# Blank rows written in attention, ScalarE's row copies between the part copies, keys loaded first in a batch, VectorE's last key part one step later

## The chip, the cores and the metric

One Trainium2 chip, one of its cores. The time is the device time of one execution in microseconds (us). Five engines of the core run their own instruction lists and meet at semaphores: TensorE (PE in the rows; its weight loads are PEld), VectorE (DVE), ScalarE (ACT), GpSimd (POOL) and SyncE (SP). SP here only issues transfers (DMAs); ScalarE and GpSimd issue some as well.

## The reference, cut to what matters

Two layers over `x` of shape 8 x 512 x 128 (8 batches, 512 tokens, 128 features). The change lies in layer 0, attention:

```python
xn = _layernorm(x)
x = x + attn(xn) + ffn(xn)            # layer 0; layer 1 follows
...
q = (x @ Wq.T + bq).reshape(b, n, H, HD)     # H = 16 heads of HD = 8
k = (x @ Wk.T + bk).reshape(b, n, H, HD)
v = (x @ Wv.T + bv).reshape(b, n, H, HD)
score = jnp.einsum('bihd,bjhd->bhij', q, k)
attn = jax.nn.softmax(score / SQRT_D, axis=-1)
o = jnp.einsum('bhij,bjhd->bihd', attn, v).reshape(b, n, f)
return o @ Wo.T + bo
...
xn = x * jax.lax.rsqrt(jnp.mean(x * x, axis=-1, keepdims=True) + eps) * ln_w   # ffn: 8 experts, the 2 best per token
logits = xn @ Wg + bg
vals, idx = jax.lax.top_k(logits, K)
```

## The kernel before, in words

The kernel runs in stages, each a block in which all engines run their own program; a stage ends when every engine has reached its end, GpSimd has cleared the stage's semaphores and all have met again.

**Preparation** (`prep`) walks over 8 chunks, one per batch of 512 tokens, as a pipeline. In the step for chunk `c`:

- VectorE normalises chunk `c + 1` (`norm`: three operations L347, L355, L363 that give `xc`, `xnS`, `xfS`), then stores the values of chunk `c` (L393), takes the rest of the keys (L399), stores the router's logits (L402) and makes the keys' last part (L406). In step 0 the moments of the last tiles and the third variance come behind that.
- TensorE transposes `xnS` and `xfS` (L427), then makes the products of queries, keys (L433), values (L437) and router (L444) from the transposed copies.
- ScalarE copies the transposed rows out of PSUM (`xnT` L267, `xfT` L271), adds the biases to queries and keys (L278) and copies the first bf16 part of each (L281); when the rests are there, it copies the second parts (L284).
- GpSimd makes the router's rows of the chunk (L318), the rest of the queries (L324) and their last part (L327). In steps 1 and 3 it first computes the scales of further chunks (`scales`, five small operations L296 to L301), for which it waits for VectorE's variance.
- SP writes the three parts of queries and keys to DRAM (L234, to `qscr` and `kscr`), in steps 1, 3 and 5 loads batch 0's keys and queries back in the form that attention wants (`load_qk`, L179 and L174), and in each step copies an eighth of the blank rows to `xs` (L242). `xs` holds the experts' token rows; a slot that no token takes stays blank. At its end SP waits until all parts and all blank rows have landed (L246).

Queries and keys are split into three bf16 parts, so the buffer `part` holds two chunks in turn; ScalarE waits with chunk `c` until the parts of chunk `c - 2` are written (L273).

**Attention** (`attention`) runs 8 batches of 16 steps `u`. In a step TensorE makes four products for the rows' maxima of a group two groups ahead (L913, `max_products`), four score products (L933) and the products with the values (L945); VectorE takes the maxima (L718); ScalarE takes the exponentials (L642). The negated maxima go through ScalarE (`neg_max`, at `u % 4 == 1`) and four small operations of GpSimd into `mrow`, and SP loads them into the rows of `QZ` (`load_max`, L554); the scores of the next group need them. From `u == 8` on the products for the maxima belong to the next batch, and wait there for all 18 loads of its keys (`KS`, 6 transfers) and queries (`QZ`, 12 transfers). SP issues in the order of its program: `load_max` for group 1, 12 transfers of queries, `load_max` for group 2, 6 transfers of keys. From batch 2 on GpSimd scatters the tokens' rows into `xs` (L610). Experts and layer 1 follow in a later stage.

Of the kernel before, what the change touches and what calls it, by code (L numbers as in the profile page):

```python
# [9 lines left out]
B, T, F, H, D = 8, 512, 128, 16, 8  # L10
# [11 lines left out]
SLOTS = 6  # L22
KROWS = SLOTS * D
# [46 lines left out]
def build(nc, a, out):  # L70
# [33 lines left out]
    with ctx:  # L104
# [76 lines left out]

        def prep(v_all, xf_tok, lg, QZ, KS, VA, s_qk):

# [3 lines left out]
            with stage() as (st, sem):  # L187
# [11 lines left out]
                part = t("part", [P, 2, 2, 3, T], BF16)  # L199
# [14 lines left out]
                s_cleared = sem("rows_cleared")  # L214
# [4 lines left out]
                s_scr = [sem(f"parts_written{p}") for p in range(2)]  # L219
                WRITES = 16 * 4  # L220

                with nc.Block() as block:
                    @block.sync
                    def _(sp):
# [4 lines left out]
                        def step(c, p, turn, edge):  # L229
# [11 lines left out]
                            part_rows = span(c, NS * CH // B)  # L241
                            sp.dma_start(xs[part_rows, :], a["blank"][part_rows, :]).then_inc(s_cleared, 16)  # L242
                        pipelined(sp, B, 2, B, 0, step)
                        for p in range(2):
                            sp.wait_ge(s_scr[p], WRITES * B // 2)
                        sp.wait_ge(s_cleared, 16 * B)  # L246

                    @block.scalar
                    def _(act):
# [12 lines left out]
                        def step(c, p, turn, edge):  # L262
                            late = edge is None or edge >= 2
# [7 lines left out]
                            nc.scalar.mul(xfT[:, p, :], ps[:, 1, :], lnw[:, 0:1]).then_inc(s_xfT, 1)  # L271
                            if late:
                                act.wait_ge(s_scr[p], turn() * WRITES)  # L273
                            for n, (s_in, s_32, s_1, s_3) in enumerate(((s_q, s_q32, s_q1, s_q3), (s_k, s_k32, s_k1, s_k3))):
# [6 lines left out]
                                nc.scalar.copy(part[:, p, n, 0, :], qk32[:, p, n, :]).then_inc(s_1, 1)  # L281
                            for n, (s_r, s_2) in enumerate(((s_qr, s_q2), (s_kr, s_k2))):
                                act.wait_ge(s_r, c + 1)
                                nc.scalar.copy(part[:, p, n, 1, :], qkr[:, n, :]).then_inc(s_2, 1)  # L284
                        pipelined(act, B, 2, 2, 2, step)
# [47 lines left out]
                    def _(dve):  # L333
# [32 lines left out]

                        dve.wait_ge(s_x[0], 16)
# [17 lines left out]
                        def step(c, p, turn, edge):  # L385
# [4 lines left out]
                            if edge is None or edge < B - 1:  # L390
                                norm(c + 1, 1 - p, second=edge == 0, late=edge is None or edge >= 1)
                            dve.wait_ge(s_v, c + 1)
# [4 lines left out]
                            if edge is None or edge >= 1:  # L397
# [7 lines left out]
                            dve.wait_ge(s_k2, c + 1)  # L405
                            nc.vector.tensor_tensor(part[:, p, 1, 2, :], qkr[:, 1, :], part[:, p, 1, 1, :],  # L406
                                                    ALU.subtract).then_inc(s_k3, 1)
# [5 lines left out]
                        pipelined(dve, B, 2, 4, 2, step)  # L413

# [34 lines left out]
        def attention(v_all, xf_tok, lg, QZ, KS, VA, s_qk, scale):  # L449
# [8 lines left out]
            with stage() as (st, sem):  # L458
# [35 lines left out]
                s_zero, s_rw = s("query_frame_zero"), s("router_weights_loaded")  # L494
# [49 lines left out]
                with nc.Block() as block:  # L544
                    @block.sync
                    def _(sp):
# [19 lines left out]
                        def step(b, p, turn, edge):  # L566
                            for g in range(G):
                                if edge == B - 1 and g == G - 1:
                                    break
                                load_max(b * 4 + (g + 1), (g + 1) % 2, (g + 1) % 4, p if g < 3 else 1 - p)  # L570
                                if g < 2 and edge != B - 1:
                                    if g == 0 and edge == 0:
                                        sp.wait_ge(s_zero, 1)
                                    if g == 0 and edge != 0:
                                        sp.wait_ge(s_sc, b * 64)
                                    load_qk(sp, QZ, KS, s_qk, b + 1, 1 - p, (g,))
# [3 lines left out]
                    def _(pool):  # L580
# [33 lines left out]
                        for b in range(B):  # L614
                            for g in range(G):
# [6 lines left out]
                                if b == 2 and g == 0:  # L622
                                    pool.wait_ge(s_placed, 1)
                                for _ in range(3):
# [10 lines left out]
                    def _(act):  # L635
# [30 lines left out]

                        def router_exp():
# [1254 lines left out]
```

## Time and profile before

| what | value |
|---|---|
| median of 3 runs | 1101.33 us (1100.93 to 1101.54) |
| the profiled execution's own time | 1101.5 us |
| its span, first to last instruction | 1099.7 us |
| busy share of the span: PE, DVE, ACT, POOL | 87%, 80%, 64%, 60% |
| preparation ends, attention starts | 93.3 us |

The span is what the rows below are counted from; 1.8 us of the profiled execution lie outside it. The busy shares are averages over stages with different limits, so a stage is read by itself. In the rows "busy" counts computing alone; the issue of a transfer is listed apart, as SPq for one on SP's queue. `[1.68 <-DMA KS<-kscr]` at a row's end says that the engine stood idle 1.68 us before it and which event ended that. Tile names carry the letter of their stage (`part_p` in preparation, `PR_a` in attention).

### The profile page before, as it was taken

To read this page: it belongs to the slowest core of one execution; us is meant where nothing else is said; L and a number is where in the kernel's file an instruction comes from. 1 tells how busy PE (TensorE), PEld (TensorE's weight loads), DVE (VectorE), ACT (ScalarE), POOL (GpSimd) and SP (SyncE) were. 2 spreads that over 40 slices of the span, in tenths; PEclk is the share of its full clock that TensorE was granted. 3 is DMA by queue.
4 is the path that set the end of the run, shared out by engine and by line. 5 is a ranking of instruction groups with operands and counts; after the bars stand their busy time and mean duration, and the time that the engine had idled before them with its cause. 6 is when DMAs were issued, how large, how long until landed. Compare 5 with 4: busy or idle time off the path is not lost. (4 is left out here: it accounts for less than half of the span.)

```text
span 1099.7 us, 16710 instructions
## 1 busy us (share of the span) xinstructions
PE 956.0 (87%) x4773; PEld 539.0 (49%) x4773; DVE 882.4 (80%) x1412; ACT 699.6 (64%) x1278; POOL 662.1 (60%) x619
## 2 busy tenths in 40 slices
PE   3675999999899999998499999999189999999994
PEld 2451223233333333332277777777056667677773
DVE  6575888987788878886389998998269999999992
ACT  4461666676667767677377777776156666767751
POOL 7761111143434444334258888886659999999894
PEclk9785899999999999999799999999689999999996
DMA  3673303040303040300344444441410111100000
GB/s 96 193 218 108 66 14 57 4 74 17 75 17 74 17 76 24 69 17 4 100 122 133 143 142 144 141 122 58 83 21 6 25 29 25 20 6 10 11 5 15
DMA packets 77802, 70.96 MB, mean 65 GB/s; under 512 B 14425, under 2 KB 68444, under 8 KB 76828
## 3 DMA queue, kind: packets, MB, share of 16 engines
q1 hardware_dynamic: 63324, 55.50, 19.6%
q0 software_dynamic: 12384, 14.04, 5.8%
q8 instruction: 35, 0.57, 0.2%
q10 hardware_dynamic: 2016, 0.50, 0.2%
q14 instruction: 43, 0.35, 0.1%
HBM read 50.86 MB, written 24.96 MB: 69 GB/s over the span
## 5 line engine op out<-in xcount | busy, mean ns | idle before, releaser
L718 DVE TENSOR_REDUCE mx_a<-ps 128x1 f32<-128x512 f32 x512 | 323.7, 682 | 75.9 <-PE ps L913 73.7
L642 ACT ACTIVATE PR_a<-ps 128x512 f32<-128x512 f32 x512 | 272.5, 601 | 110.3 <-PE ps L933 103.5
L913 PE MATMUL ps<-KS,QZ 96*128 96x512 bf16 x512 | 203.8, 400 | 23.4 <-PEq L119 11.4
L933 PE MATMUL ps<-QZ,KS 99*128 99x512 bf16 x512 | 195.4, 387 | 11.0 <-ACT PR_a L642 9.8
L156 POOL TENSOR_TENSOR mrow_a<-nm_a,unit_col 16x128 bf16<-16x128 f32 x32 | 12.4, 389 | 255.9 <-ACT nm_a L648 255.9
L1478 POOL TENSOR_TENSOR pv<-ex,qkv 128x2048 f32<-128x2048 f32 x32 | 150.6, 4708 | 11.8 <-ACT ex L1709 11.7
L913 PEld LDWEIGHTS ps<-KS,QZ 96*128 96x128 bf16 x512 | 50.3, 98 | 186.5 <-DVE mx_a L718 133.5
L945 PE MATMUL ps<-PR_a,VA 128*32 128x512 f32 x1024 | 137.3, 608 | 0.7 <-ACT PR_a L642 0.7
L1786 PE MATMUL ps<-prod,ident 128*128 128x256 f32 x512 | 114.2, 381 | 8.1 <-issue 7.5
L1146 POOL TENSOR_TENSOR w_lo_e<-raw_e,w_hi_e 128x512 fp32r<-128x512 f32 x69 | 95.4, 1394 | 40.1 <-ACT w_hi_e L1175 38.8
L1152 POOL DMA_INDIRECT ytok<-yt_e,dest_e x92 | 94.0, 1022 | 31.4 <-issue 24.1
L1786 PEld LDWEIGHTS ps<-prod,ident 128*128 128x128 f32 x512 | 96.1, 190 | 24.2 <-issue 11.6
L1242 DVE SCALAR_TENSOR_TENSOR h_e<-ps,bias_e,act_a_e 128x512 f32<-128x512 f32 x92 | 68.7, 746 | 18.4 <-ACT act_a_e L1193 17.6
L1591 DVE TENSOR_REDUCE o<-pv 128x128 f32<-128x2048 f32 x32 | 72.2, 2258 | 12.7 <-POOL pv L1478 12.7
L1279 DVE TENSOR_TENSOR h_lo_e<-h_e,h_hi_e 128x512 fp32r<-128x512 f32 x92 | 81.4, 885 | 0.0
L933 PEld LDWEIGHTS ps<-QZ,KS 99*128 99x128 bf16 x512 | 50.0, 99 | 63.2 <-ACT PR_a L642 22.9
L1293 PE MATMUL ps<-x_hi_e,w_hi_e 128*128 128x512 f32 x184 | 79.2, 431 | 0.9
L610 POOL DMA_INDIRECT xs<-xf_tok,place x64 | 62.8, 981 | 20.8 <-issue 16.2
L1294 PE MATMUL ps<-x_lo_e,w_hi_e 128*128 128x512 f32 x184 | 73.3, 398 | 0.0
L1295 PE MATMUL ps<-x_hi_e,w_lo_e 128*128 128x512 f32 x184 | 73.1, 398 | 0.0
L161 DVE TENSOR_TENSOR prod<-ps,qkv 128x1792 f32<-128x1792 f32 x32 | 63.1, 2012 | 5.3 <-ACT qkv L1688 5.2
L1193 ACT ACTIVATE act_a_e<-ps,bias_e 128x512 f32<-128x512 f32 x92 | 63.4, 690 | 2.4 <-PE ps L1295 2.3
(239 smaller groups left out, 1789.1 us busy)
## 6 DMA issues: line engine op xcount, KB each, us to landing
QZ<-qscr SPq DMA_DIRECT2D x96, 64.0 KB
xs<-in_blank SPq DMA_DIRECT2D x8, 759.0 KB, 6.3
xt_e<-xs SPq DMA_DIRECT2D x23, 264.0 KB
raw_e<-in_W1a SPq DMA_DIRECT2D x23, 256.0 KB, 2.9
raw_e<-in_W1b SPq DMA_DIRECT2D x23, 256.0 KB, 3.3
raw_e<-in_W SPq DMA_DIRECT2D x23, 256.0 KB, 3.6
x_tok<-ytok POOLq DMA_DIRECT2D x14, 256.0 KB, 5.1
qscr<-part_p SPq DMA_DIRECT2D x16, 192.0 KB, 4.0
```

Source lines behind the costliest of these rows:

```text
L642: nc.scalar.activation(PR[:, u % 2, j, :], ps[:, pos % 3, :], ACT.Exp, scale=scale).then_inc(s_pr, 1)
L718: nc.vector.reduce_max(mx[:, g % 2, col:col + 1], ps[:, max_bank(g, u, i), :], AX.X).then_inc(s_mxr, 1)
L913: nc.tensor.matmul(ps[:, max_bank(g, u, i), :], q[:, qt * P:(qt + 1) * P], kk, start=True, stop=True).then_inc(s_mxp, 1)
L933: nc.tensor.matmul(ps[:, pos % 3, :], k[:, kt * P:(kt + 1) * P], q, start=True, stop=True).then_inc(s_sc, 1)
L945: last = nc.tensor.matmul(ps[32 * j:32 * j + 32, AVB, :], VA[:, p, kt * H + 4 * j + g, at:at + 32], PR[:, u % 2, j, :], start=(g % 2 == 0 ...
L1146: nc.gpsimd.tensor_tensor(w_lo[s % NB][:, n, :], raw[s % 2][:, n, :], w_hi[s % NB][:, n, :].bitcast(FP32), ALU.subtract).then_inc(s_wlo, 1)
L1152: nc.gpsimd.indirect_dma_start(out=ytok[:, :], out_offset=bass.IndirectOffsetOnAxis(ap=dest[:, s % 4, i:i + 1], axis=0), in_=yt[:, s % 2, ...
L1279: nc.vector.tensor_tensor(h_lo[:, ft, :], h32[:, ft % 2, :], h_hi[:, ft, :].bitcast(FP32), ALU.subtract).then_inc(s_lo, 1)
L1293: nc.tensor.matmul(out, hi, m_hi, start=start, stop=False)
L1294: nc.tensor.matmul(out, hi, m_lo, start=False, stop=False)
L1478: nc.gpsimd.tensor_tensor(pv[:, k, :].rearrange("p (h d g) -> p h d g", d=D, g=H), ex[:, j % 2, k, :].rearrange("p (h g) -> p h g", g=H).u ...
L1786: last = nc.tensor.matmul(ps[:, SC, k * HH:(k + 1) * HH], ident[:, :], prod[:, j % 2, k, d * HH:(d + 1) * HH], start=d == 0, stop=d == D - 1)
```

## The change

Four edits. The blank rows are no longer copied by SP in preparation but by ScalarE in attention, at `u = 2, 6, 10, 14` of batches 0 and 1, and GpSimd waits for them before its first scatter; SP no longer waits for its writes at preparation's end, and the buffer `part` and the semaphores of its writes live on into attention, where SP waits for them before its first load of keys. In preparation ScalarE copies the transposed rows of chunk `c + 1` between the first and the second part copies of chunk `c`. VectorE makes the keys' last part one step later, behind the normalisation. In a batch SP issues the six transfers of the keys first.

```diff
         def prep(...):
...
-                            part_rows = span(c, NS * CH // B)
-                            sp.dma_start(xs[part_rows, :], a["blank"][part_rows, :]).then_inc(s_cleared, 16)
                         pipelined(sp, B, 2, B, 0, step)
-                        for p in range(2):
-                            sp.wait_ge(s_scr[p], WRITES * B // 2)
-                        sp.wait_ge(s_cleared, 16 * B)
...
-                        def step(c, p, turn, edge):
-                            late = edge is None or edge >= 2
+                        def rows_T(c, p, late):
                             act.wait_ge(s_tn, c + 1)
...
+                        def step(c, p, turn, edge):
+                            late = edge is None or edge >= 2
                             if late:
                                 act.wait_ge(s_scr[p], turn() * WRITES)
...
                                 nc.scalar.copy(part[:, p, n, 0, :], qk32[:, p, n, :]).then_inc(s_1, 1)
+                            if edge is None or edge < B - 1:
+                                rows_T(c + 1, 1 - p, edge is None or edge >= 1)
                             for n, (s_r, s_2) in enumerate(((s_qr, s_q2), (s_kr, s_k2))):
                                 act.wait_ge(s_r, c + 1)
                                 nc.scalar.copy(part[:, p, n, 1, :], qkr[:, n, :]).then_inc(s_2, 1)
+                        rows_T(0, 0, False)
                         pipelined(act, B, 2, 2, 2, step)
...
+                        def last_key_part(c, p):
+                            dve.wait_ge(s_k2, c + 1)
+                            nc.vector.tensor_tensor(part[:, p, 1, 2, :], qkr[:, 1, :], part[:, p, 1, 1, :],
+                                                    ALU.subtract).then_inc(s_k3, 1)
...
                                 norm(c + 1, 1 - p, second=edge == 0, late=edge is None or edge >= 1)
+                            if edge is None or edge >= 1:
+                                last_key_part(c - 1, 1 - p)
                             dve.wait_ge(s_v, c + 1)
...
-                            dve.wait_ge(s_k2, c + 1)
-                            nc.vector.tensor_tensor(part[:, p, 1, 2, :], qkr[:, 1, :], part[:, p, 1, 1, :],
-                                                    ALU.subtract).then_inc(s_k3, 1)
...
+                        last_key_part(B - 1, 1)
...
         def attention(...):
...
+                                if g == 0 and edge != B - 1:
+                                    if edge == 0:
+                                        for half in range(2):
+                                            sp.wait_ge(s_scr[half], WRITES * B // 2)
+                                    if edge != 0:
+                                        sp.wait_ge(s_sc, b * 64)
+                                    load_qk(sp, QZ, KS, s_qk, b + 1, 1 - p, (1,))
                                 load_max(b * 4 + (g + 1), (g + 1) % 2, (g + 1) % 4, p if g < 3 else 1 - p)
-                                if g < 2 and edge != B - 1:
-                                    if g == 0 and edge == 0:
+                                if g == 0 and edge != B - 1:
+                                    if edge == 0:
                                         sp.wait_ge(s_zero, 1)
-                                    if g == 0 and edge != 0:
-                                        sp.wait_ge(s_sc, b * 64)
-                                    load_qk(sp, QZ, KS, s_qk, b + 1, 1 - p, (g,))
+                                    load_qk(sp, QZ, KS, s_qk, b + 1, 1 - p, (0,))
...
                                     pool.wait_ge(s_placed, 1)
+                                    pool.wait_ge(s_cleared, 16 * 8)
...
+                        def blank_rows(n):
+                            rows = span(n, NS * CH // 8)
+                            act.dma_start(xs[rows, :], a["blank"][rows, :]).then_inc(s_cleared, 16)
...
+                                if edge in (0, 1) and u % 4 == 2:
+                                    blank_rows(4 * edge + u // 4)
```

**ScalarE in preparation.** Before, from the biases of chunk 0 (L278) to those of chunk 1; `xnT` and `xfT` are the copies of the transposed rows, `part_p` the bf16 parts:

```order
L278 ACTIVATE qk_p<-ps,bqk_p 128x512
L281 CAST part_p<-qk_p 128x512
L278 ACTIVATE qk_p<-ps,bqk_p 128x512
L281 CAST part_p<-qk_p 128x512
L284 CAST part_p<-qkr_p 128x512 x2
L267 COPY xnT_p<-ps 128x512
L271 ACTIVATE xfT_p<-ps,lnw 128x512
L278 ACTIVATE qk_p<-ps,bqk_p 128x512
```

The same place of the changed kernel (its lines are L272, L275, L280, L258, L262 in place of L278, L281, L284, L267, L271):

```order
L272 ACTIVATE qk_p<-ps,bqk_p 128x512
L275 CAST part<-qk_p 128x512
L272 ACTIVATE qk_p<-ps,bqk_p 128x512
L275 CAST part<-qk_p 128x512
L258 COPY xnT_p<-ps 128x512
L262 ACTIVATE xfT_p<-ps,lnw 128x512
L280 CAST part<-qkr_p 128x512 x2
L272 ACTIVATE qk_p<-ps,bqk_p 128x512
```

The two copies for chunk 1 stand ahead of the second part copies of chunk 0, which wait for the rests from GpSimd and VectorE.

**SP in attention.** Before, the issues of batch 0 behind the last weight load; `QZ<-mrow_a` is a `load_max`:

```order
L564 DMA w_a<-in_w_down 128x352
L554 DMA QZ<-mrow_a 1x16x128 x3
L174 DMA QZ<-qscr 8x8x512 x12
L554 DMA QZ<-mrow_a 1x16x128 x3
L179 DMA KS<-kscr 24x4096
L179 DMA KS<-kscr 16x4096
L179 DMA KS<-kscr 8x4096
```

The same place of the changed kernel:

```order
L566 DMA w_a<-in_w_down 128x352
L180 DMA KS<-kscr 24x4096
L180 DMA KS<-kscr 16x4096
L180 DMA KS<-kscr 8x4096
L180 DMA KS<-kscr 24x4096
L180 DMA KS<-kscr 16x4096
L180 DMA KS<-kscr 8x4096
L556 DMA QZ<-mrow_a 1x16x128 x3
L175 DMA QZ<-qscr 8x8x512 x12
L556 DMA QZ<-mrow_a 1x16x128 x9
```

The six transfers of keys stand ahead of the first `load_max` instead of behind the second; the queries keep their place and are now the last of the 18 loads.

**ScalarE in attention.** In the changed kernel, batch 0 from its first steps on; `nm_a` is `neg_max`, `PR_a` an exponential, `xs<-in_blank` an eighth of the blank rows (759 KB):

```order
L656 ACTIVATE nm_a<-ps 16x128
L650 ACTIVATE PR_a<-ps 128x512 x4
L677 DMA xs<-in_blank 16x12144
L650 ACTIVATE PR_a<-ps 128x512 x12
L656 ACTIVATE nm_a<-ps 16x128
L650 ACTIVATE PR_a<-ps 128x512 x4
L677 DMA xs<-in_blank 16x12144
```

Before, the same exponentials and `neg_max` follow one another without the two transfers; now each stands four exponentials behind a `neg_max`.

## Rows read from the trace of the kernel before

**Rows 1.** Busy time by stretch: us; PE, PEld, DVE, ACT, POOL; clock, DMA, GB/s.
```profile
350.00:415.00 65.00, 61.38 (x355) 20.69 (x354) 52.57 (x87) 45.20 (x90) 24.90 (x37) 1.00 0.24 47
```

**Rows 2.** Waits of the first 94 us: total, times, longest (us).
```profile
PE ps L433 <- ACT xnT_p L267: 17.2, 7, 6.2
```

**Rows 3.** Timeline, end of preparation: start, us, engine, line [idle before].
```profile
84.78 1.49 SPq L234 DMA_DIRECT2D kscr<-part_p  x2
...
86.31 0.61 SPq L242 DMA_DIRECT2D xs<-in_blank  x1
...
93.32 1.01 PE L913 MATMUL ps<-KS,QZ 96*128 96x512 bf16 x2 [11.43 <-PEq L119]
```

**Rows 4.** Waits of SP's queue.
```profile
SPq L246 <- DMA xs<-in_blank: 5.3, 1, 5.3
```

**Rows 5.** Timeline of GpSimd in preparation.
```profile
35.02 1.15 POOL L324 TENSOR_TENSOR qkr_p<-qk_p,part_p 128x512 f32<-128x512 f32 x1
...
36.90 1.15 POOL L327 TENSOR_TENSOR part_p<-qkr_p,part_p 128x512 bf16<-128x512 f32 x1 [0.73 <-ACT part_p L284]
...
41.45 1.16 POOL L324 TENSOR_TENSOR qkr_p<-qk_p,part_p 128x512 f32<-128x512 f32 x1 [1.95 <-ACT part_p L281]
...
44.75 2.71 POOL L296 TENSOR_TENSOR small_p<-small_p 128x12 f32<-128x12 f32 x1
...
52.52 1.60 POOL L324 TENSOR_TENSOR qkr_p<-qk_p,part_p 128x512 f32<-128x512 f32 x1
...
79.76 1.16 POOL L324 TENSOR_TENSOR qkr_p<-qk_p,part_p 128x512 f32<-128x512 f32 x1 [3.51 <-ACT part_p L281]
```

**Rows 6.** Timeline of ScalarE: row copies of chunks 5 and 6.
```profile
62.27 0.58 ACT L267 COPY xnT_p<-ps 128x512 f32<-128x512 f32 x1
...
68.30 0.58 ACT L267 COPY xnT_p<-ps 128x512 f32<-128x512 f32 x1
```

**Rows 7.** Timeline of VectorE: last key part of chunk 0.
```profile
24.45 1.20 DVE L406 TENSOR_TENSOR part_p<-qkr_p,part_p 128x512 bf16<-128x512 f32 x1 [0.58 <-ACT part_p L284]
```

**Rows 8.** Durations by line: min, median, max ns.
```profile
L318 POOL TENSOR_TENSOR xf_tok<-xnS_p,small_p x8: 1035/1486/1490, 20.6 to 74.8; 128x512 f32<-128x512 f32 x8
...
L347 DVE TENSOR_TENSOR xc_p<-x_tok,small_p x8: 674/1108/1524, 7.7 to 69.5; 128x512 f32<-128x512 f32 x8
```

**Rows 9.** Key parts' writes by tile: time to landing.
```profile
DMA to landing us min/median/max: 3.0/4.2/5.3
```

**Rows 10.** SP's issues in attention, first batch.
```profile
121.00 9.11 SPq L174 DMA_DIRECT2D QZ<-qscr  x12
...
131.53 1.83 SPq L554 DMA_DIRECT2D QZ<-mrow_a  x3
...
133.41 2.38 SPq L179 DMA_DIRECT2D KS<-kscr  x6
```

**Rows 11.** TensorE's wait in the first batch.
```profile
142.27 0.39 PE L913 MATMUL ps<-KS,QZ 96*128 96x512 bf16 x1 [1.68 <-DMA KS<-kscr]
```

**Rows 12.** By line, attention: TensorE's idle time at L913.
```profile
  DMA KS<-kscr: 14.9, 8
```

**Rows 13.** Timeline of ScalarE: copies of the two output halves, batches 3, 4.
```profile
298.71 0.58 ACT L659 COPY OA_a<-ps 128x512 f32<-128x512 f32 x1 [0.81 <-PE ps L945]
...
327.49 0.58 ACT L659 COPY OA_a<-ps 128x512 f32<-128x512 f32 x1 [0.89 <-PE ps L945]
...
352.99 0.58 ACT L659 COPY OA_a<-ps 128x512 f32<-128x512 f32 x1 [0.82 <-PE ps L945]
...
377.96 0.58 ACT L659 COPY OA_a<-ps 128x512 f32<-128x512 f32 x1 [0.91 <-PE ps L945]
```

**Rows 14.** Blank rows' issue and landing by line.
```profile
L242 SPq DMA_DIRECT2D xs<-in_blank x8: 558/612/1135, 27.9 to 86.3; - x8
...
DMA to landing us min/median/max: 5.1/6.3/7.5
```

**Rows 15.** Timeline of ScalarE: one step of a batch.
```profile
122.20 2.06 ACT L642 ACTIVATE PR_a<-ps 128x512 f32<-128x512 f32 x4 [0.83 <-PE ps L933]
```

More of the change, by code:

```diff
@@ L22 @@
 SLOTS = 6
+WRITES = 16 * 4
 KROWS = SLOTS * D
@@ L180, in load_qk, with prep @@
                             row += rows
-        def prep(v_all, xf_tok, lg, QZ, KS, VA, s_qk):
+        def prep(v_all, xf_tok, lg, part, QZ, KS, VA, s_qk, s_scr):
             with stage() as (st, sem):
@@ L198, in prep @@
                 qkr = t("qkr", [P, 2, T])
-                part = t("part", [P, 2, 2, 3, T], BF16)
                 bv = t("bv", [P, F])
@@ L213, in prep @@
                 s_xnT, s_xfT, s_rows = sem("xnT_ready"), sem("xfT_ready"), sem("xf_rows_kept")
-                s_cleared = sem("rows_cleared")
                 s_q, s_k, s_v, s_lg = sem("q_product"), sem("k_product"), sem("v_product"), sem("router_product")
@@ L218, in prep @@
                 s_q3, s_k3, s_vs, s_lgs = sem("q_part3"), sem("k_part3"), sem("v_stored"), sem("logits_stored")
-                s_scr = [sem(f"parts_written{p}") for p in range(2)]
-                WRITES = 16 * 4
                 with nc.Block() as block:
@@ L447, in _, with attention @@
                         pipelined(pe, B, 2, 2, 2, step)
-        def attention(v_all, xf_tok, lg, QZ, KS, VA, s_qk, scale):
+        def attention(v_all, xf_tok, lg, QZ, KS, VA, s_qk, s_scr, scale):
             with stage() as (st, sem):
@@ L493, in attention @@
                 s_w, s_xb = s("wo_loaded"), s("bias_added")
-                s_zero, s_rw = s("query_frame_zero"), s("router_weights_loaded")
+                s_zero, s_rw, s_cleared = s("query_frame_zero"), s("router_weights_loaded"), s("rows_cleared")
                 s_gate, s_gap, s_gexp, s_chosen = s("router_step"), s("router_gap"), s("router_exp"), s("experts_chosen")
@@ L1832, in build @@
             s_qk = [v_stack.enter_context(nc.semaphore(f"qk_loaded{p}")) for p in range(2)]
+            s_scr = [v_stack.enter_context(nc.semaphore(f"parts_written{p}")) for p in range(2)]
             xf_tok = sb("xf_tok", [P, NT, XW], FP32, v_stack)
@@ L1835, in build @@
             lg = sb("lg", [P, NT, E], FP32, v_stack)
+            part = sb("part", [P, 2, 2, 3, T], BF16, v_stack)
             QZ = sb("QZ", [P, 2, 8, 2, T], BF16, v_stack)
@@ L1838, in build @@
             VA = sb("VA", [P, 2, TT * H, VW], FP32, v_stack)
-            prep(v_all, xf_tok, lg, QZ, KS, VA, s_qk)
-            attention(v_all, xf_tok, lg, QZ, KS, VA, s_qk, 1.0 / F ** 0.5)
+            prep(v_all, xf_tok, lg, part, QZ, KS, VA, s_qk, s_scr)
+            attention(v_all, xf_tok, lg, QZ, KS, VA, s_qk, s_scr, 1.0 / F ** 0.5)
         with stage() as (st, sem):
```

## The prediction

> **What bounds the kernel now.** I first read the busy time by stretch, since the page's shares average stages with different limits. In the middle of attention TensorE is busy 61.4 of 65 us and VectorE 52.6 [rows 1]: TensorE sets the pace there, and what it stands idle for is lost one for one. Preparation, the first 93 us, has no such engine, so there I read the waits: TensorE stood 17.2 us, seven times, before the first product of a chunk, waiting for ScalarE's copy of the transposed rows [rows 2]. That copy stands behind the second part copies, which wait for GpSimd's rest; so the chunks hardly overlap. Then the end of preparation: SP issues its last write of parts at 84.78 to 86.27 and its last blank rows at 86.31 to 86.92, waits 5.3 us for these to land, and attention's first product comes at 93.32 [rows 3, 4]. In attention I looked for TensorE's idle time by what ended it: 14.9 us at eight places were ended by the loads of the next batch's keys, the weight loads' idle time counted in [rows 12]. Experts and layer 1 come in a later stage behind a meeting of all engines; a microsecond won ahead of it is one at the end.
>
> **The tail of preparation.** Without the blank rows SP's last act is the key write. From its end, 86.27, to the end of the wait, 92.22, lie 5.95 us; the other 1.1 us up to 93.32 are the engines' meeting and stay [rows 3, 4]. So 5.95 us go, whatever else happens. The written parts need not land before attention starts, for SP asks for them only ahead of its load of batch 1's keys, which stands behind the weight loads; they then have had far more than the 5.3 us of the slowest landing [rows 9].
>
> **The steps of preparation.** I follow GpSimd's query rest (L324), through which every chunk goes. Before, it started at 35.02 for chunk 1, 41.45 for chunk 2, 52.52 for chunk 3 and 79.76 for chunk 7 [rows 5].
> - Chunk 1 waits for the third scales, these for VectorE's variance, and that stood behind the last key part of chunk 0 (0.58 us of waiting and 1.20 of work [rows 7]). That part moves behind the next normalisation, so the variance is about 1.7 us earlier: 33.3.
> - Chunk 2. The row copies and products now come while ScalarE would wait for GpSimd anyway. What is left is GpSimd's own string: L324 1.15, its wait for the part copy 0.73, L327 1.15 [rows 5], L318 1.49 [rows 8], so 37.8; with one VectorE operation of 0.7 in the way (next paragraph) 38.5. That is 2.9 us won.
> - Chunk 3: the fourth scales stand on GpSimd from 44.75 to chunk 3's L318 [rows 5], and nothing shortens them. From 41.45 to 52.52 are 11.1 us, of which I take 0.2 off: 49.4, still 3.1 won.
> - Chunks 4 to 7: four steps. Before they took 27.2 us, the quickest step 6.03 (the row copies at 62.27 and 68.30 [rows 6]). I take 6.2 each, 24.8, so 74.2 in place of 79.76.
> - From there GpSimd needs 1.16 + 0.73 + 1.15 up to the last query part at 77.2; SP's four writes take 1.3 and 1.5 us; they end at 80.0 in place of 86.27. **The steps give 6.3 us, with the tail 12.2**, and attention starts near 81.1.
>
> Why not less than 6.2 a step? VectorE and GpSimd hinder each other: L347 takes 674 ns at best and up to 1524, and L318 1035 and up to 1490 [rows 8]. A step holds five such VectorE operations and three of GpSimd, which one after another would be 5 x 0.69 + 1.04 + 1.15 + 1.15 = 6.8 us; the quickest step, 6.03, lies a little under that, so most of them exclude each other. The Trainium skill (SBUF — State Buffer, section "SBUF: two separate sides") says that a VectorE instruction with two SBUF inputs and a GpSimd instruction that reads SBUF lock each other out for a whole instruction. The doubled durations agree. Taken strictly it makes four steps of 6.8, and the end 2.4 us later. It speaks against the change, which packs more of these operations together; I stay with the measured 6.03 and a little.
>
> The key part's delay has a price of its own: the part buffer is free again only when the write has landed, and ScalarE waits for that two chunks later. VectorE 0.9, SP's second issue 0.65, landing 4.2 [rows 9], then a step of ScalarE of about 4.8: 10.6 us for two steps, less than 12.4. It binds only from a landing of 6.0 on, and without the blank rows in the same queue landings should be shorter than the 3.0 to 5.3 seen.
>
> **Keys first.** Before, SP issued the queries from 121.00 to 130.11, then a load of maxima rows, then the keys from 133.41 to 135.79 [rows 10]; TensorE stood 1.68 us until 142.27, 6.5 us after the last issue [rows 11]. After, the keys are issued a dozen microseconds earlier, ahead of a load that waits for GpSimd, and the last loads are the queries, still out by 130.1. Landing in 4.2 to 6.5 us [rows 9, 11], they are there at 134.3 to 136.6, when TensorE asks at 142.27 - 1.68 = 140.59. The wait goes. What it is worth I take from ScalarE's copies of the output halves, eight steps apart: 28.78 us in batch 3 and 24.97 in batch 4, the shortest [rows 13]. Over batches 1 to 6 (12 copies, four of them shown) the excess over 24.97 adds up to 8.9 us; batch 0 brings at most its 1.68, of which I count 1.2, as VectorE has router work there. **10.1 us.** Bounds: nothing if the queries come late instead; 14.9 if all idle time counted [rows 12].
>
> The load of maxima rows for group 1 now stands behind six key issues of 2.38 us. In batch 0 these fit between the weight loads and the time when GpSimd's rows are ready; later the keys go out once the batch before has issued its last scores, a step or more ahead. I count nothing; the cover is that step, about 3 us.
>
> **Blank rows on ScalarE.** Eight issues of 0.56 to 1.14 us, median 0.61 [rows 14], if ScalarE's queue is as quick as SP's. A step of four exponentials is 2.06 us with 0.83 us idle [rows 15], so the median is hidden; at the longest 0.3 us stick out, 2.4 us for eight. Then the transfers: 759 KB each, 5.1 to 7.5 us to landing [rows 14]. Each is issued one step behind `neg_max`, just when SP issues the three small loads of maxima rows for the next group. TensorE needs those about 4.1 us after their issue (133.36, and one step of some 3 us ahead of 140.59 [rows 10, 11]). If they wait for the whole blank transfer they come 6.3 - 4.1 = 2.2 us late, 18 us for eight; if they slip between, nothing. I take 2 us in all, near the lower end, since the small loads are issued first or side by side with the blank rows. Here the Trainium skill (DMA: Bandwidth & Descriptors, section "Issuing engines are not separate DMA queues") speaks against the change: transfers from different engines run on the same 16 DMA engines and interleave, so another queue saves only issue time. No row of before shows two such queues at once in attention.
>
> **Sum.** 1099.7 - 12.2 - 10.1 + 2 = 1079.4 us of span, with 1.8 outside it 1081.2; the median of the runs is 0.2 below the profiled execution, so **1081 us**.
>
> **The rivals.**
> - *The steps stay slow*: the port or the part buffer takes what the row copies give. Left are the tail 5.95, the variance 1.7 and the keys 10.1, less 2: 1085.6. For it speaks that the quickest step is nearly full; against it that the other steps took longer. With strict exclusion, 6.8 a step, it is 1083.6; the Trainium skill's rule above would have it so.
> - *The steps go at ScalarE's own pace*, eight instructions of about 0.6 us (0.58 the row copy [rows 6]), 4.8 us: four times 1.4 less, 1075. For it: what excludes is not the whole instruction.
> - *The queries are the new wait*: the keys bring nothing, 1091. It needs them to land 10.5 us after issue; against it stand 6.5 us for the keys, which are as many bytes.
> - *Slower*: the blank rows hold up the maxima rows in batches 0 and 1 by their longest landing, 7.5 - 4.1 = 3.4 us, eight times, 27 us: 1106. It decides from 3.1 us each on, where it eats the 22.3 won and 2.2 more. The Trainium skill's second rule above points this way, and gives no size.
> - *Nothing comes of it*: an end later than attention hides all. A stage behind a meeting of all engines leaves no room for that.
>
> **How the numbers follow.** About 0.2%, 2.2 us, is what a measurement of this kernel can tell from no change. Forecast 0.57; slow steps 0.15; quick steps 0.12; queries 0.08; slower 0.05; nothing 0.03. The likeliest is 1081; its neighbours reach from 1075 to 1091, and with the blank rows' cost between 0 and a few microseconds 1073 to 1090 leaves out no more than 2 in 10. Faster 0.92, same 0.03, slower 0.05.
>
> **What would show it.** Right: attention's first product near 81; no SP wait for blank rows at preparation's end; TensorE's wait for ScalarE's row copies, 17.2 us before, down to a few; row copies 6 to 6.5 us apart from chunk 4 on; no wait of L913 for a load; eight steps between the halves at 25 us in every batch; no wait of the scores for maxima rows. Wrong: ScalarE waiting for written parts in preparation, idle time of L913 ended by a query load, score products waiting for `mrow` in batches 0 and 1, or exponentials held up by an issue of over 1 us.

## The result and the profile after

The changed kernel takes 1081.6 us (median of four runs, 1079.52 to 1082.66) where the kernel before took 1101.43 beside it: a ratio of 0.983, 95% interval 0.9805 to 0.9856. The forecast was 1081. The profiled execution has a span of 1080.8 us.

The parts of the span: attention's first product comes at 80.05 us (before: 93.32), the last copy of an output half starts at 506.82 (before: 527.18), and behind that copy lie 573.98 us (before: 572.52). So preparation gave 13.27 us and attention 7.09, and 1.46 were lost again behind it. That last number isn't the change's: in the twelve profiles below that stage lasts from 569.3 to 576.0 us.

The busy time of the stretch of [rows 1] (us, then PE, PEld, DVE, ACT, POOL, clock, DMA share, GB/s):

```profile
350.00:415.00 65.00, 62.74 (x361) 20.67 (x361) 53.55 (x89) 46.70 (x93) 26.57 (x41) 1.00 0.28 53
```

TensorE is busy 1.4 us longer of the same 65. The waits of the first 94 us, in answer to [rows 2], and a new one:

```profile
PE ps L435 <- ACT xnT_p L258: 7.5, 5, 2.2
...
ACT qk_p L272 <- DMA kscr<-part: 5.0, 3, 2.6
```

TensorE's wait for row copies fell from 17.2 to 7.5 us. ScalarE now waits for written parts, which the text had named as a sign against it. The end of preparation in the timeline, in answer to [rows 3] (the wait of [rows 4] has no counterpart):

```profile
77.44 1.38 SPq L231 DMA_DIRECT2D kscr<-part  x2
...
80.05 1.98 PE L927 MATMUL ps<-KS,QZ 96*128 96x512 bf16 x4 [6.98 <-PEq L120]
```

From the end of the last key write, 78.82, to the first product are 1.2 us. GpSimd's query rests (L321 here) of chunks 1, 2, 3 and 7, as in [rows 5]:

```profile
33.92 1.59 POOL L321 TENSOR_TENSOR qkr_p<-qk_p,part 128x512 f32<-128x512 f32 x1
39.21 1.69 POOL L321 TENSOR_TENSOR qkr_p<-qk_p,part 128x512 f32<-128x512 f32 x1
50.12 1.60 POOL L321 TENSOR_TENSOR qkr_p<-qk_p,part 128x512 f32<-128x512 f32 x1
...
73.08 1.15 POOL L321 TENSOR_TENSOR qkr_p<-qk_p,part 128x512 f32<-128x512 f32 x1
```

Forecast were 33.3, 38.5, 49.4 and 74.2: each early one 0.6 to 0.7 late, the last one 1.1 early. In attention no max product (L927) waits for a load any more; what is left of loads on TensorE's side are the maxima rows:

```profile
PE ps L947 <- DMA QZ<-mrow_a: 1.1, 2, 0.8
...
PEld ps L947 <- DMA QZ<-mrow_a: 3.6, 6, 1.1
```

The copies of the output halves of batches 3 and 4, in answer to [rows 13], stand 24.96 and 24.98 us apart, where they stood 28.78 and 24.97:

```profile
284.15 0.59 ACT L667 COPY OA_a<-ps 128x512 f32<-128x512 f32 x1 [0.81 <-PE ps L959]
309.11 0.59 ACT L667 COPY OA_a<-ps 128x512 f32<-128x512 f32 x1 [0.89 <-PE ps L959]
334.60 0.59 ACT L667 COPY OA_a<-ps 128x512 f32<-128x512 f32 x1 [0.81 <-PE ps L959]
359.58 0.59 ACT L667 COPY OA_a<-ps 128x512 f32<-128x512 f32 x1 [0.90 <-PE ps L959]
```

And the blank rows on ScalarE's queue, by line, as in [rows 14]: 0.50 us to issue where SP took 0.61, and 4.9 us to land where it was 6.3.

```profile
L677 ACTq DMA_DIRECT2D xs<-in_blank x8: 496/497/600, 107.1 to 199.7; - x8
...
DMA to landing us min/median/max: 4.7/4.9/6.0
```

### The profile page after: what moved, and what is told of

The parts are those of the page before. It is cut to its first block and busy times, and to the rows that moved or that the text cites. A ratio compares the mean times of both kernels' runs of the same rounds, so it can differ in the third digit from the quotient of the medians.

```text
span 1080.8 us, 16712 instructions
## 1 busy us (share of the span) xinstructions
PE 955.3 (88%) x4773; PEld 538.7 (50%) x4773; DVE 885.6 (82%) x1412; ACT 699.5 (65%) x1278; POOL 664.4 (61%) x619
## 3 DMA queue, kind: packets, MB, share of 16 engines
HBM read 50.86 MB, written 24.96 MB: 70 GB/s over the span
## 5 line engine op out<-in xcount | busy, mean ns | idle before, releaser
L927 PE MATMUL ps<-KS,QZ 96*128 96x512 bf16 x512 | 203.0, 399 | 12.8 <-PEq L120 7.0
L959 PE MATMUL ps<-PR_a,VA 128*32 128x512 f32 x1024 | 137.7, 610 | 0.7 <-ACT PR_a L650 0.7
L927 PEld LDWEIGHTS ps<-KS,QZ 96*128 96x128 bf16 x512 | 50.2, 98 | 175.4 <-DVE mx_a L732 133.5
```

The lines of the kernel that those rows point to most:

```text
L927: nc.tensor.matmul(ps[:, max_bank(g, u, i), :], q[:, qt * P:(qt + 1) * P], kk, start=True, stop=True).then_inc(s_mxp, 1)
L959: last = nc.tensor.matmul(ps[32 * j:32 * j + 32, AVB, :], VA[:, p, kt * H + 4 * j + g, at:at + 32], PR[:, u % 2, j, :], start=(g % 2 == 0 ...
```

## The experiments

Theory: preparation was a chain that the row copies' late place held together; the blank rows cost their tail alone; the keys' order removed a real wait of TensorE; the blank rows are nearly free in attention. The rivals give preparation's gain to the blank rows' traffic or to the key part. Each kernel is the changed kernel with the edit shown. "First product" is attention's first max product in the timeline; "attention" runs from there to the start of the last copy of an output half; "behind" is the rest of the span. The four kernels of each letter ran together on one chip, with the kernel before between them; ratios are to that.

| kernel | median us | ratio, 95% interval | first product | attention | behind |
|---|---|---|---|---|---|
| before | 1101.43 | | 93.32 | 433.86 | 572.52 |
| changed | 1081.60 | 0.9831 (0.9805, 0.9856) | 80.05 | 426.77 | 573.98 |
| e1 queries first | 1095.76 | 0.9955 (0.9933, 0.9976) | 80.33 | 439.43 | 576.04 |
| e2 blanks in preparation | 1089.53 | 0.9908 (0.9885, 0.9932) | 89.97 | 423.99 | 571.24 |
| e3 row copies back | 1083.22 | 0.9849 (0.9824, 0.9874) | 82.82 | 426.33 | 570.45 |
| e4 key part back | 1090.42 | 0.9911 (0.9888, 0.9933) | 88.41 | 425.90 | 573.59 |
| f1 control | 1080.36 | 0.9825 (0.9801, 0.9849) | 80.10 | 426.06 | 572.34 |
| f2 both back | 1085.34 | 0.9874 (0.9853, 0.9896) | 86.43 | 429.14 | 572.83 |
| f3 four part buffers | 1081.69 | 0.9841 (0.9819, 0.9863) | 79.29 | 428.19 | 572.22 |
| f4 blanks at step 0 | 1082.22 | 0.9846 (0.9824, 0.9869) | 80.28 | 425.16 | 573.16 |
| g1 f3, queries early | 1079.71 | 0.9815 (0.9789, 0.9840) | 79.42 | 427.87 | 569.31 |
| g2 g1 and f4 | 1079.81 | 0.9813 (0.9790, 0.9836) | 78.04 | 425.59 | 572.97 |
| g3 key copy first | 1086.06 | 0.9858 (0.9834, 0.9882) | 84.17 | 427.30 | 573.33 |
| g4 blanks not waited for | 1082.03 | 0.9841 (0.9813, 0.9868) | 84.08 | 424.12 | 571.80 |

First product, attention and "behind" are read from one profiled execution of each kernel. The first product is the sharpest: four kernels with the same preparation have it at 80.05, 80.10, 80.28 and 80.33, but two others (g1 and g2) are 1.4 us apart, so a difference of 2 us counts and one of 0.5 doesn't. Attention is sharp to a microsecond or two, the stage behind it only to several. f2's profiled execution is its longest, 1090.33 us, and its attention is 3 us longer than the control's.

**e1.** The loads of attention in the old order.

```diff
-    load_qk(..., b + 1, 1 - p, (1,))      # keys
     load_max(b * 4 + (g + 1), ...)
-    load_qk(..., b + 1, 1 - p, (0,))      # queries
+    if g < 2: load_qk(..., b + 1, 1 - p, (g,))
```

> The changed kernel with one part undone: in attention SP loads maxima rows, then the next batch's queries, and the keys only after the next maxima rows, as before the change. Row copies, key part and blank rows stay changed. Theory (the keys' order removed TensorE's wait, worth what the eight-step intervals of batches 1 to 6 lost, 8.4 us): the wait of the max products for the keys is back with some 13 to 15 us of idle time, the intervals of batches 1 to 6 scatter between 25 and 29 us again, attention is 8 to 9 us longer, the time about 1090 against 1081.6. Rival (TensorE only swaps that wait for another one, and attention became shorter because the blank rows no longer stand in its start): intervals stay at 25.0, the time within 2 us of 1081.6.

The wait is back; by waits of TensorE before a product, where before had 9.3, 5 times, 2.8 at the longest (with the weight loads' share, as [rows 12] counts, 22.6 for 14.9):

```profile
PE ps L924 <- DMA KS<-kscr: 12.8, 7, 3.9
```

Attention is 13.4 us longer than the control's, more than the 8 to 9 expected. The theory's direction holds and its size doesn't: the late keys cost more than they did before the change, where attention was 433.86. Most of it lies in the two batches that now have the blank rows: their intervals are 31.2 and 30.7 us (before 28.2 and 25.3, control 27.3 and 25.3). That the blank rows cause it isn't shown. Part of it is the granted clock. The windows around the longest of these waits, 3.87 us until 190.00:

```profile
184.00:190.00 6.00, 2.13 (x13) 0.37 (x12) 2.88 (x7) 2.48 (x5) 0.00 (x0) 0.83 0.51 87
190.00:194.00 4.00, 4.00 (x15) 1.08 (x15) 2.08 (x3) 1.94 (x4) 1.09 (x3) 0.50 0.00 0
```

After standing idle TensorE ran the next 4 us at 0.50, the lower of its two levels (1.2 of 2.4 GHz), so this wait cost more than its own length. Without blank rows in either, e2's attention against that of before gives the order of the loads alone: 433.86 - 423.99 = 9.9 us.

**e2.** The blank rows in SP's queue in preparation, and waited for.

```diff
+    sp.dma_start(xs[part_rows, :], a["blank"][part_rows, :]).then_inc(s_cleared, 16)   # each SP step
...
+    sp.wait_ge(s_cleared, 16 * B)         # end of preparation
-    blank_rows(4 * edge + u // 4)         # ScalarE, attention
```

> The changed kernel with the blank rows back on SP in preparation, one write a step behind the key write, and waited for at preparation's end; attention issues none. Theory (the blank rows cost their tail, 5.95 us, and nothing else, and are nearly free in attention): attention's first product 6 us later, near 86, the steps of chunks 4 to 7 still 5.4 to 6.9 us, attention's length within 0.5 us of 426.8, the time 1087 to 1088. Rival A (their traffic also slowed the part writes, so that ScalarE waits longer for written parts): first product at 88 or later, time 1089 or more. Rival B (on ScalarE they cost a good part of what they cost in preparation): attention 2 us or more shorter, time 1085 or less.

The first product comes 9.9 us later: rival A's number, not the theory's 6. GpSimd's last query rest is at 76.12 in place of 73.08, so about 3 us are lost in the steps, and all of it in one: from chunk 5's rest to chunk 6's it takes 9.90 us where it took 6.88, and there ScalarE waits 5.3 us for written parts (9.5 in all, where it was 5.0). In attention the blank rows cost 426.06 - 423.99 = 2.1 us by the control, 2.8 by the first profile of the changed kernel: not "nearly free", but what was counted for them.

**g4.** As e2, but the end of preparation doesn't wait; GpSimd waits for the blank rows before its first scatter.

```diff
-    sp.wait_ge(s_cleared, 16 * B)
```

> The changed kernel with the blank rows in SP's queue in preparation as in e2, but nobody waits for them at its end; GpSimd waits for them before the first scatter, as in the changed kernel. Theory (of the 9.9 us that e2 lost in preparation 3.0 are slower steps, since the part writes land later among 759 KB of blank rows a step, and 6.9 are the last issue and the wait): first product at 83 to 84.5, attention 423.5 to 425 us long, so the last output copy 0.5 to 2.5 us later than the control's 506.16. Rival (the blank rows still on their way hold up attention's first loads): attention 426 or longer.

All within the theory's numbers; the last copy of an output half is 2.0 us later than the control's. The wait alone is 89.97 - 84.08 = 5.9 us (0.4 of it is already there at GpSimd's last query rest, 76.12 against 75.71), and the other 4 us of e2 come from the blank rows' place in SP's queue: 2.5 in the steps, 1.5 behind the last rest. By time g4 is only 1.7 us behind the control's median, on another chip, since its attention is as short as e2's.

**e3 and e4.** One of the two moves undone.

```diff
 e3, ScalarE:
-    rows_T(c + 1, 1 - p, ...)             # between the part copies
+    rows_T(c, p, late)                    # first in its own step
 e4, VectorE:
-    last_key_part(c - 1, 1 - p)           # behind the next normalisation
+    last_key_part(c, p)                   # behind the logits of its own step
```

> The changed kernel with ScalarE's two row copies back at the start of their own step, behind the second part copies of the chunk before. Theory (the row copies' place made the chunks overlap; steps gained 7.3 us, of which 1.7 are the earlier variance): TensorE's wait for the row copies rises from 7.5 us to about 17, the first product comes 5 to 6 us later than 80.05, the time is 1086.5 to 1088. Rival (the steps became quicker because the blank rows left SP's queue and the key part moved): first product within 2 us of 80, the time 1081 to 1084.

> The changed kernel with VectorE's last key part back at the end of its own step, behind the router logits. Theory (its delay is worth only the earlier variance, 1.7 us at chunk 1, and nothing in the later steps): first product 1 to 2 us later, the time 1082.5 to 1083.5. Rival A (the delay costs more in the loop of the part buffer, since ScalarE waited 5.0 us for written parts, than the variance gives): that wait falls to 1 us or less and the first product comes 1 to 3 us earlier, time 1079 to 1081. Rival B (without the delay VectorE stands waiting for the second part copies, which now come behind the row copies, and the normalisation of the next chunk is late): steps of chunks 4 to 7 at 6.2 us or more, first product 4 us or more later, time above 1085.

Here the theory falls. With the row copies back the first product is only 2.8 us later; with the key part back it is 8.4 us later, as rival B of e4 had it.

**f1 and f2.** The control, and both moves undone.

> The changed kernel unchanged, on the chip of the three runs beside it, so that they have a yardstick of their own. Both theories: 1081 to 1084, first product of attention at 80 (0.3 either way), attention 425 to 427 us long. If its parts differ from the first profile by more than 1 us, differences of that size in the stage behind attention say nothing.

> The changed kernel with both the row copies and the last key part back at their old places in preparation; blank rows stay in attention, keys stay first. The corner of the square that the kernel before does not show, since there the blank rows are in SP's queue. Theory (the two moves are one: with only the row copies moved, VectorE's key part closes a ring through ScalarE's row copies and costs 8 us; with neither, the ring is shorter): GpSimd's last query rest at 78 to 80 as before the change, first product at 85 to 87, so between one move alone (82.8 with only the key part moved, 88.4 with only the row copies moved). Rival (the blank rows in SP's queue were what slowed the steps): first product at 82 or earlier.

f1 agrees with the first profile to 0.05 us in the first product and 0.7 in attention. f2 fills the square of first products: neither move 86.43, key part alone 82.82 (-3.6), row copies alone 88.41 (+2.0), both 80.10 (-6.3). GpSimd's last query rest gives the same order (79.13, 75.97, 81.53, 73.24), and so do the ratios of the times (0.9874, 0.9849, 0.9911, 0.9825). So the row copies' new place by itself makes preparation slower; behind a moved key part it is worth 2.7 us. And against the kernel before, 93.32, the blank rows' leaving alone gave 6.9 us, of which GpSimd's last query rest (79.13 for 79.76) shows 0.6 as quicker steps.

The blank rows are a third corner. With them in SP's queue the two moves together bring only 93.32 - 89.97 = 3.35 us (before against e2), without them 6.3; and their leaving is worth 6.9 us with the old orders and 9.9 with the new.

**g3.** Why e4 is slow. e4 with ScalarE's order changed.

```diff
+    k2 copy of chunk c
     rows_T(c + 1, 1 - p, ...)
     q2 copy of chunk c
-    k2 copy of chunk c
```

> e4 (last key part back at its old place, row copies moved) with one order changed: ScalarE makes the key's second part copy ahead of the next chunk's row copies, and the query's behind them. Theory (in e4 a ring of 7.5 to 8.0 us a step: VectorE's key part waits for ScalarE's key copy, this stands behind the row copies, these wait for TensorE's transposes, these for the normalisation that stands behind the key part before): the ring is open, VectorE's wait for the copy falls from 18.7 us to under 8, first product 2 us or more earlier than e4's 88.41, at 83 to 86.4. Rival (in its old place the key part delays the normalisation whatever ScalarE's order is): first product at 87.5 or later.

VectorE's waits for the key's second part copy, in e4 and in g3:

```profile
DVE part L366 <- ACT part L280: 18.7, 8, 5.7
```

```profile
DVE part L367 <- ACT part L277: 4.7, 8, 0.6
```

The first product is at 84.17, 4.2 us earlier than e4's, so the ring is shown: the key part waits for ScalarE's key copy, that stood behind the next chunk's row copies, these wait for TensorE's transposes, these for a normalisation, and the next normalisation stands behind the key part. Its opening gives back half of e4's loss. The 4.1 us that are left to the control aren't taken apart; part is g3's own, whose query copy stands later: GpSimd's last query part starts 3.4 us after the last rest, in the control 1.9. In the timeline of VectorE in e4 the normalisation (L344) follows the waiting key part at once:

```profile
63.96 1.23 DVE L366 TENSOR_TENSOR part<-qkr_p,part 128x512 bf16<-128x512 f32 x1 [1.78 <-ACT part L280]
65.11 1.52 DVE L344 TENSOR_TENSOR xc_p<-x_tok,small_p 128x512 f32<-128x512 f32 x1
```

**f3.** Four part buffers.

```diff
-part = sb("part", [P, 2, 2, 3, T], BF16, v_stack)
+part = sb("part", [P, 4, 2, 3, T], BF16, v_stack)      # index c % 4; the steps written out
```

> The changed kernel with four part buffers in place of two, so that ScalarE never waits for a written part of two chunks before (ScalarE's, GpSimd's and VectorE's steps are written out for that, no loop is left in them). Theory (the 6.88 us step among those of 5.3 to 5.4 is the part buffer's, and these waits are 5.0 us in all, part of it in slack): that wait is gone, steps of chunks 4 to 7 all 5.3 to 5.5, first product 1.5 to 3 us earlier than 80.05, time 1079 to 1082 beside the control. Rival (the steps are bound by the engines alone, and the wait is slack): first product within 0.5 us of the control's.

ScalarE's wait is gone and GpSimd's last query rest is at 71.19, 2.05 us earlier than the control's 73.24 (0.36 of that was there at chunk 3), with one step still at 6.03 us. But the first product comes only 0.8 us earlier: between theory and rival. SP's timeline in f3 says where the rest went:

```profile
68.20 4.35 SPq L175 DMA_DIRECT2D QZ<-qscr  x6
72.60 1.34 SPq L231 DMA_DIRECT2D qscr<-part  x2
73.98 1.27 SPq L231 DMA_DIRECT2D kscr<-part  x2
75.30 1.36 SPq L231 DMA_DIRECT2D qscr<-part  x2
76.70 1.37 SPq L231 DMA_DIRECT2D kscr<-part  x2
```

Six query issues for batch 0 and four writes stand back to back: the last query part was ready at 73.07 + 1.15 = 74.22, its write began at 75.30. In the changed kernel such issues stand in front of one of ScalarE's three waits for written parts, the one of 1.63 us; the longest, 2.60, ends 12 us before the first of them:

```profile
44.67 0.69 ACT L272 ACTIVATE qk_p<-ps,bqk_p 128x512 f32<-128x512 f32 x1 [2.60 <-DMA kscr<-part]
...
56.66 4.45 SPq L175 DMA_DIRECT2D QZ<-qscr  x6
61.16 1.35 SPq L231 DMA_DIRECT2D qscr<-part  x2
62.55 1.32 SPq L231 DMA_DIRECT2D kscr<-part  x2
...
59.87 1.52 DVE L366 TENSOR_TENSOR part<-qkr_p,part 128x512 bf16<-128x512 f32 x1
...
66.28 0.69 ACT L272 ACTIVATE qk_p<-ps,bqk_p 128x512 f32<-128x512 f32 x1 [1.63 <-DMA kscr<-part]
```

VectorE's key part was ready at 59.87 + 1.52 = 61.39 and its write began at 62.55, 1.2 us later.

**f4.** The blank writes two steps earlier.

```diff
-    if edge in (0, 1) and u % 4 == 2:
+    if edge in (0, 1) and u % 4 == 0:
```

> The changed kernel with each blank write issued two steps earlier in its group (steps 0, 4, 8, 12 of batches 0 and 1, not 2, 6, 10, 14), so that it no longer starts beside the three loads of maxima rows but 6 to 10 us ahead of the next. Theory (the blank rows cost attention 2 to 2.8 us because the maxima rows wait behind or among them): the score products' waits for mrow fall below 1 us in all, attention is 424 to 425 us long, 2 us less than the control's. Rival (the cost is ScalarE's issue time, or the batch 1 loads of queries and keys that share the DMA engines): attention within 0.7 us of the control's.

Attention is 0.9 us shorter than the control's and TensorE's and its weight loads' waits for maxima rows fall from 2.6 and 5.0 us to 1.9 and 2.9: between the two expectations, and inside what attention varies by. The time doesn't show it.

**g1 and g2.** f3 with batch 0's queries issued a step earlier, and then with f4's edit.

```diff
-    if edge in (3, 5):
+    if edge in (2, 4):
```

> Four part buffers as in f3, and SP issues the two halves of batch 0's queries behind the writes of chunks 2 and 4, not of 3 and 5. Theory (in f3 the six query issues, 4.35 us from 68.20 on, held up the writes of the last two chunks, so that only 0.8 of the 2.05 us that GpSimd had won reached the end): SP's last key write follows VectorE's last part at once, first product at 77.9 to 78.5, so 1.6 to 2.2 us before the control's 80.10 and about 1 before f3's 79.29. Rival (something else ends preparation there): first product within 0.3 us of f3's.

> g1 and in attention the blank writes at steps 0, 4, 8, 12 of batches 0 and 1 as in f4. The version that the runs point to. Theory (terms add: 1.6 to 2.2 us of preparation and 0.9 of attention): first product as in g1, attention 425 to 425.5 us long, time 1077.5 to 1079 where the changed kernel had 1080.4 to 1081.6. Rival (the terms lie within what TensorE's granted clock makes of attention from run to run): 1080 to 1082.

The two have the same preparation, and it ended at 79.42 in one and 78.04 in the other: one fits the theory, one the rival. GpSimd's last query rest tells them apart. It starts at 72.56 in g1 and at 71.19 in g2, so g1 lost its 1.4 us ahead of it, and at 71.19 in f3 too. From there to the first product are 8.10 us in f3, 6.86 in g1, 6.85 in g2 and 6.86 in the control. In g2 SP's write follows the last query part, ready at 74.22 as in f3, at once:

```profile
74.25 1.25 SPq L231 DMA_DIRECT2D qscr<-part  x2
```

So the issues cost f3 1.2 us at its end, as the theory had it; the rest of the spread is preparation's own from run to run. In g2 the waits for maxima rows are 0.8 and 1.1 us, as in e2 with no blank rows in attention. But attention, 425.59, holds an interval of 26.47 us in batch 4, where the changed kernel has 24.98 (last section). By median and interval neither is told from the control: no faster version is shown.

## Why the prediction was right

The time stands, and so do the mechanisms of the tail, the keys and the blank rows. Preparation's steps came out at the right size for reasons that are partly wrong, and that is luck.

- **Tail, 5.95 us.** Measured 5.9 for the wait (e2 against g4); with the few slower steps the blank rows' leaving gave 6.9 (before against f2). But tail and steps weren't two terms: with the blank rows left in SP's queue the steps' moves give 3.35 (f2's paragraph).
- **Steps, 6.3 us.** Measured 86.43 - 80.10 = 6.3, but not from what the text named. "Chunk 1 waits" put the key part's delay down at 1.7 us for the earlier variance (measured 1.1: chunk 1's rest at 33.92 for 35.02), and the rest to the row copies. The square says otherwise: the row copies gain nothing until the key part has moved, and lose 2.0 without it. What the step missed is that VectorE takes its work in order: a key part that waits for ScalarE holds up the next normalisation.
- **"I take 6.2 each" fails**: 5.30, 5.39, 6.88 and 5.39. The quickest step of before was no floor. What fills the quick steps is GpSimd's own string, in part lengthened (last section); its rows in the changed kernel, from chunk 4's query rest to chunk 5's:

```profile
55.42 1.69 POOL L321 TENSOR_TENSOR qkr_p<-qk_p,part 128x512 f32<-128x512 f32 x1
57.84 1.56 POOL L324 TENSOR_TENSOR part<-qkr_p,part 128x512 bf16<-128x512 f32 x1 [0.73 <-ACT part L280]
59.36 1.48 POOL L315 TENSOR_TENSOR xf_tok<-xnS_p,small_p 128x512 f32<-128x512 f32 x1
60.81 1.61 POOL L321 TENSOR_TENSOR qkr_p<-qk_p,part 128x512 f32<-128x512 f32 x1
```

- **"It binds only from a landing of 6.0 on" fails too.** The key parts now land in 2.7 to 5.0 us, 3.0 in the middle, as thought; yet ScalarE waits 5.0 us. The sum had VectorE at 0.9, SP's issue at 0.65 and the landing at 4.2. In the wait that ends at 66.28, counted from ScalarE's key copy (done at 58.29), they are 3.1, 2.5 and 2.4: the landing was as short as hoped, but VectorE's normalisation stands in front of the key part, and SP's issues in front of its write, 1.2 us of it behind batch 0's queries. The errors have opposite signs: quicker steps and one step of 6.88, for four of 6.2, which is why chunk 7 came out 1.1 us early.
- **Keys first, 10.1 us.** Measured 9.9 with no blank rows beside it. Of batch 0's share, counted as 1.2, the first profile shows none (28.66 for 28.23 us, at a granted clock of 0.81 near its end), the control 0.9 (27.33).
- **Blank rows in attention, +2.** Measured 2.1, and 2.8 in the first profile. ScalarE's issues cost nothing visible. The loads of maxima rows look like what carries it: in g2 their waits are back at e2's, and attention without its one late interval (1.5 us) is 424.1 for e2's 423.99. In f4 the time did not show it. The slower rival needed 3.1 us at each of eight places and got about a tenth.
- **Sum.** 6.9 + 6.3 + 9.9 - 2.1 = 21.0 us against the 20.3 forecast; these are stations on one way from before to the control, so that they add up tests nothing. The medians give 19.8 and, by the control's chip, 1099.63 - 1080.36 = 19.3. The difference lies within what the stage behind attention does from run to run.

## What to carry to other kernels

Two moves on engines that wait for each other in a ring aren't two terms of a sum: measure all four corners, for one of them can lose alone. When a wait is costed, write down every instruction in order on every queue of the loop, SP's load issues too; both steps that failed here had left out neighbours in an in-order queue. When one measure scatters between equal kernels, read a second point ahead of it: GpSimd's last rest settled what the first product left open. A transfer whose landing matters later belongs in a queue where nothing small and urgent stands behind it, and at a time when no small load is due.

## What was not expected of the hardware

- **VectorE and GpSimd side by side.** In the control the shortest durations of VectorE's five operations on two on-chip operands (L344, L352, L360, L366, L403) and GpSimd's three (L315, L321, L324) add up to 6.75 us, and two steps in a row took 5.30 and 5.38. So they lengthen each other (L321 from 1.15 to 1.68) without excluding each other wholly. The Trainium skill (SBUF — State Buffer, section "SBUF: two separate sides") calls it an exclusive lock for the whole instruction; a sum of whole durations the measurement rules out. Row by row the exclusion is nearly whole, as in the control here:

```profile
55.22 0.69 DVE L403 TENSOR_TENSOR qkr_p<-qk_p,part 128x512 f32<-128x512 f32 x1 [0.24 <-ACT part L275]
...
55.93 1.54 DVE L344 TENSOR_TENSOR xc_p<-x_tok,small_p 128x512 f32<-128x512 f32 x1
...
55.24 1.68 POOL L321 TENSOR_TENSOR qkr_p<-qk_p,part 128x512 f32<-128x512 f32 x1
```

  If L321 did its shortest 1.15 us only after L403's end at 55.91, it would end at 57.06; it ends at 56.92. L344's shortest 0.68 behind that would end at 57.60; it ends at 57.47. In these rows the two engines overlap by 0.13 to 0.14 us at each change from one to the other and by no more; eight operations a step at that rate would make about 1.1 of the 1.4 us, an estimate from these rows.
- **A late restart in the kernels with written-out steps.** f3, g1 and g2 all have one interval of 26.5 us, at the border of batches 4 and 5. ScalarE's timeline in g2 there:

```profile
355.43 1.08 ACT L650 ACTIVATE PR_a<-ps 128x512 f32<-128x512 f32 x2 [3.07 <-PE ps L959]
```

  The value products that the profile names as its releaser (L959, 1.06 us from 353.69) had ended at 354.75, so at least 0.7 us have no cause in the records. These are ScalarE's first two exponentials of batch 5; in the control they start 0.4 us after their first score products begin, here 2.9 us. It is the place where the loop over batches goes round; why only in these kernels stays open.
